# A graph layer on one core: the first part with more gather and result buffers, unrolled groups, and the table fill on ScalarE's queue

## The chip, the cores and the metric

The kernel runs on one core of a Trainium2 chip. The metric is the device time of one execution in microseconds. The profile comes from one execution of its own, so its times are held against its own span, and the result against the median of the runs.

## What is computed

There are 100000 atoms with 128 features in float32, and 25000 edges sorted by target atom `src`, with 64 attributes each and a source atom `dst`. With ssp(v) = softplus(v) - ln 2:

```python
xa = ssp(x)
g = rbf @ W_k2f
xi = ssp(xa @ W_i + b_i)
xj_feat = ssp(xa @ W_j + b_j)
pxj = g * xj_feat[idx_j]
xj = jax.ops.segment_sum(pxj, idx_i, num_segments=n_atoms)
m = xi + xj
for l in range(W_res1.shape[0]):
    y = ssp(m)
    m = m + (ssp(y @ W_res1[l] + b_res1[l]) @ W_res2[l] + b_res2[l])
m = ssp(m)
return u * x + (m @ W_out + b_out)
```

The result is the layer norm of x plus that value. In the call, `idx_i` is the kernel's `src` (where messages are summed) and `idx_j` its `dst` (whose row of x is read).

## The kernel before

The kernel has two parts, and the second can start only when the last message has been added to a table in DRAM, `message_sums` (`acc` in the code, about 51 MB).

The **first part** walks over 49 steps, one pair of 1024-atom groups and one group of 512 edges in each. For the atoms of a step it computes `xi` and stores it to DRAM (`store_xi`, L310); for the edges it gathers the x rows of `dst`, computes the messages, sums those with equal target inside the group by a comparison matrix (`same`, L764) and matmuls (L998) into `comb` (L773), and adds the 512 rows to the table.

- *SP* (L249) issues all plain DMAs from one queue in program order: indices, first loads, weights, then in `around` (L331) the next half of x (`next_x`, L319, which waits until the buffer has been transposed), the store of `xi`, and the attributes and target indices of an edge group (`next_edges`). The table must hold its start value before anything is added: `fill_table` (L315) writes it in 36 chunks, twelve ahead of each of the first three calls of `around`.
- *POOL* (L407) issues the indirect DMAs. `gather` (L431) copies four columns of indices to `dst_now`, waits for the copy and issues four gathers of 128 rows into one of two buffers `xe`. Its `step` (L444) waits until PE has transposed edge group g (`s_xT`), gathers group g + 1, then waits for the table, for `comb` of group g - 2 and for the landing of all earlier scatters (`s_sc`), and issues four scatters with addition (L459).
- *PE*, *ACT* and *DVE* run the step in four units of 512 atoms, each with its share of the edge work. PE transposes x (L940) and multiplies (L928), ACT takes exp and ln, DVE caps and moves. An edge group is spread over three steps: transposes of the gathered rows at step g (L968), attributes and products at g + 1, summing and `comb` at g + 2. `edges` (L234) drives this: the first two and the last three calls of `step` are written out and the others stand in a hardware loop over pairs of steps.
- Before the first step PE and DVE work out the biases of both parts. That of the first part is ready after L689, then a chain of small operations follows for the second (L695 to L716), and PE waits for `s_bias` at L921.

The **second part** (`softplus`, `layer`, `add_x`, `normalise`) takes 49 pairs through the residual layers. It starts with `load_xj` at L363, behind the wait for all scatters (L362).

The order of each engine's work is written out by hand; there is no planner.

## Time and profile before

| | |
|---|---|
| Median of 3 runs | 2415.85 us |
| Lowest, highest | 2413.06, 2416.81 us |
| Span of the profiled execution | 2422.8 us |
| Instructions in it | 40512 |
| PE, DVE, ACT, POOL busy | 84%, 71%, 83%, 73% |
| Moved by DMA | 406.44 MB |

The profiled execution is 7 us over the median. A busy share is a mean over the whole span, and the two parts of the kernel differ, so the table by stretches says more than these shares. In a timeline each row has the start in us, the duration in us, engine, line, operation and tiles, and in square brackets the idle time of the engine just before it with what ended it; "issue" there means that the profile shows nothing that was waited for.

### The profile page before, as it was taken

Reading aid. Unit: us, or ns where it says so; the run is one execution under the profiler, and the core shown is the slowest. Engines: PE = TensorE matmul, PEld = TensorE weight load, DVE = VectorE, ACT = ScalarE, POOL = GpSimd, SP = SyncE. Lnnn points to the kernel's source line nnn. Section 1 sums busy time; section 2 is a strip of 40 time slices with the busy share of each in tenths; the row PEclk is TensorE's granted clock in tenths of the full one; section 3 lists DMA queues with packets and bytes.
Section 4 is the critical chain, followed back from the end, with each engine's and each line's share of the span. In section 5 each row is a group of like instructions: output and inputs, shape, how many; then the busy total and the mean of one; then the engine's idle time right before and its main releaser. Section 6 shows DMA issues by size and latency. Waiting matters only on the chain.

```text
span 2422.8 us, 40512 instructions
## 1 busy us (share of the span) xinstructions
PE 2031.6 (84%) x9092; PEld 1235.6 (51%) x9187; DVE 1712.8 (71%) x4297; ACT 2011.3 (83%) x3726; POOL 1771.1 (73%) x1931
## 2 busy tenths in 40 slices
PE   2338888888878769999999999999999999999995
PEld 1337778888877634444444444444444444444442
DVE  2236676666766547777777788877777777777885
ACT  1236777777776569999999999999999999999995
POOL 3027777777777648888888788888888888888876
PEclk8679998899998889999999999999999999999998
DMA  9988787777887733333333333333333333333331
GB/s 341 425 333 210 207 215 208 205 196 209 213 210 196 178 110 131 128 128 128 127 138 133 135 139 137 132 139 139 139 139 139 135 130 127 128 126 133 139 130 61
DMA packets 160414, 406.44 MB, mean 168 GB/s; under 512 B 43848, under 2 KB 71246, under 8 KB 155790
## 3 DMA queue, kind: packets, MB, share of 16 engines
q1 hardware_dynamic: 125902, 380.55, 43.6%
q0 software_dynamic: 34496, 25.72, 7.8%
q8 instruction: 5, 0.08, 0.0%
q14 instruction: 11, 0.09, 0.0%
HBM read 238.69 MB, written 167.51 MB: 168 GB/s over the span
## 4 chain that ended last, share of the span: by engine, by line
ACT 36%; PE 19%; issue 7%; DVE 2%; POOL 1%; ACTq 1%; POOLq 0%; DVEq 0%
ACT e L637 19%; ACT t L642 17%; PE ps L1033 8%; PE ps L1042 7%; PE ps L1022 4%; DVE uf L816 1%; ACTq L635 1%; POOL z L506 0%; POOL xj_nat L485 0%; POOL rstd L495 0%; POOL message_sums L459 0%; DVE z L841 0%; DVE stats L850 0%; DVE mv L859 0%; POOLq L76 0%
## 5 line engine op out<-in xcount | busy, mean ns | idle before, releaser
L1033 PE MATMUL ps<-ug,w 128*128 128x512 f32 x2352 | 1160.5, 616 | 96.2 <-DVE ug L816 96.1
L816 DVE SCALAR_TENSOR_TENSOR ug<-t,ps 128x512 f32<-128x512 f32 x1176 | 763.7, 686 | 239.6 <-ACT t L642 220.1
L637 ACT ACTIVATE e<-ps 128x512 f32<-128x512 f32 x1372 | 796.7, 658 | 67.5 <-PE ps L1022 36.6
L642 ACT ACTIVATE t<-e,expb 128x512 f32<-128x512 f32 x1176 | 813.0, 772 | 0.0
L1033 PEld LDWEIGHTS ps<-ug,w 128*128 128x128 f32 x2352 | 393.7, 189 | 793.1 <-DVE ug L816 643.5
L459 POOL DMA_INDIRECT message_sums<-comb,rows x196 | 314.8, 1606 | 196.9 <-issue 139.0
L485 POOL TENSOR_TENSOR xj_nat<-xj_nat,xi_nat 128x1024 f32<-128x1024 f32 x98 | 231.8, 2366 | 255.1 <-DMA xi_nat<-atom_layer_results 249.8
L506 POOL TENSOR_SCALAR z<-z,rstd,shift 128x128 f32<-128x128 f32 x784 | 338.1, 448 | 20.8 <-POOL shift L501 20.8
L567 ACT ACTIVATE e<-ps 128x512 f32<-128x512 f32 x196 | 117.6, 600 | 241.1 <-PE ps L928 174.7
L729 DVE SCALAR_TENSOR_TENSOR z<-t,ps 128x512 f32<-128x512 f32 x196 | 134.5, 686 | 205.7 <-ACT t L574 154.4
L437 POOL DMA_INDIRECT xe<-in_x_dram,dst_now x196 | 194.9, 994 | 87.4 <-issue 44.7
L940 PE MATMUL ps<-ident,x_nat 128*128 128x128 f32 x784 | 128.1, 289 | 128.7 <-DMA x_nat<-in_x_dram 90.9
L470 POOL TENSOR_TENSOR x_nat<-x_nat,u 128x1024 f32<-128x1024 f32 x98 | 229.9, 2368 | 6.5 <-DMA x_nat<-in_x_dram 6.5
L477 POOL TENSOR_TENSOR x_nat<-x_nat,brow 128x1024 f32<-128x1024 f32 x98 | 230.9, 2380 | 0.0
L928 PEld LDWEIGHTS ps<-wi,ug 128*128 128x128 f32 x1568 | 218.2, 202 | 9.0
L928 PE MATMUL ps<-wi,ug 128*128 128x128 f32 x1568 | 217.1, 284 | 5.1 <-issue 1.3
L1042 PEld LDWEIGHTS ps<-wo,uf 128*128 128x128 f32 x1568 | 190.3, 192 | 24.3 <-issue 22.9
L1042 PE MATMUL ps<-wo,uf 128*128 128x128 f32 x1568 | 199.1, 275 | 0.3 <-DVE uf L816 0.2
L816 DVE SCALAR_TENSOR_TENSOR uf<-t,ps 128x512 f32<-128x512 f32 x196 | 127.2, 688 | 87.8 <-ACT t L642 87.8
L850 DVE BATCH_NORM_STATS2 stats<-z 128x6 f32<-128x128 f32 x784 | 169.3, 279 | 0.0
L940 PEld LDWEIGHTS ps<-ident,x_nat 128*128 128x128 f32 x784 | 97.7, 150 | 136.6 <-DMA x_nat<-in_x_dram 56.2
L495 POOL TENSOR_TENSOR rstd<-veps,minus_half 128x8 f32<-128x8 f32 x98 | 160.9, 1642 | 7.7
(96 smaller groups left out, 2232.1 us busy)
## 6 DMA issues: line engine op xcount, KB each, us to landing
x_nat<-in_x_dram SPq DMA_DIRECT2D x196, 512.0 KB
message_sums<-start_rows SPq DMA_DIRECT2D x36, 1408.0 KB
atom_layer_results<-z SPq DMA_DIRECT2D x98, 512.0 KB
xi_nat<-atom_layer_results SPq DMA_DIRECT2D x98, 512.0 KB, 4.5
xj_nat<-message_sums SPq DMA_DIRECT2D x98, 512.0 KB, 3.5
out_dram<-z SPq DMA_DIRECT2D x98, 512.0 KB, 2.6
srow<-in_src_dram SPq DMA_DIRECT2D x48, 256.0 KB
attr<-in_edge_attr_dram SPq DMA_DIRECT2D x48, 128.0 KB
```

Source lines behind the costliest of these rows:

```text
L459: nc.gpsimd.indirect_dma_start(out=acc, out_offset=bass.IndirectOffsetOnAxis(ap=rows[:, p, j:j + 1], axis=0), in_=comb[:, p, j * F:(j + 1) ...
L470: nc.gpsimd.tensor_tensor(out=x_nat[:, q, :, :], in0=x_nat[:, q, :, :], in1=u1[:, :].unsqueeze(1).to_broadcast((128, TILES, F)), op=ALU.mu ...
L477: nc.gpsimd.tensor_tensor(out=x_nat[:, q, :, :], in0=x_nat[:, q, :, :], in1=brow[:, 2, :].unsqueeze(1).to_broadcast((128, TILES, F)), op=A ...
L485: nc.gpsimd.tensor_tensor(out=xj_nat[:, q, :, :], in0=xj_nat[:, q, :, :], in1=xi_nat[:, q, :, :], op=ALU.add).then_inc(s_add, 1)
L506: last = nc.gpsimd.tensor_scalar(z[:, q, j, :], z[:, q, j, :], rstd[:, q, j:j + 1], shift[:, q, j:j + 1], ALU.mult, ALU.add)
L637: nc.scalar.activation(e[:, q, h * HALF:(h + 1) * HALF], ps[:, lo + h, :], ACT.Exp, **kw).then_inc(s_exp, 1)
L642: nc.scalar.activation(t[:, q, h * HALF:(h + 1) * HALF], e[:, q, h * HALF:(h + 1) * HALF], ACT.Ln, bias=one).then_inc(s_log, 1)
L816: nc.vector.scalar_tensor_tensor(out=target[:, q, half], in0=t[:, q, half], scalar=CAP, in1=ps[:, lo + h, :], op0=ALU.min, op1=ALU.max).th ...
L928: last = nc.tensor.matmul(o[:, j * F:(j + 1) * F], tiles[:, j * 128:(j + 1) * 128], w, start=False, stop=True, skip_group_check=True)
L940: last = nc.tensor.transpose(ps[:, 4 + b, j * 128:(j + 1) * 128], x_nat[:, u // 2, 4 * b + j, :], ident[:, :])
L1033: nc.tensor.matmul(ps[:, lo + h, :], w, ug[:, q, h * HALF:(h + 1) * HALF], start=bool(s % 2), stop=True, skip_group_check=not s % 2).then_ ...
L1042: last = nc.tensor.matmul(ps[:, 4 * q + 2 + h, j * F:(j + 1) * F], uf[:, q, c * 128:(c + 1) * 128], wo[:, :], start=True, stop=True)
```

## The change

- `edges` is a plain Python loop, so the 49 steps of all engines are written out, with no hardware loop in the first part.
- There are 24 buffers for gathered rows. Ten are of their own; fourteen lie in tiles of the second part (`xj_nat`, `xi_nat`, `uf`, half of `ug`), and the first load of `xi` for the second part waits until the last gathered group has been transposed. `comb` and `rows` have 20 buffers.
- POOL issues gather g for all 49 groups and, from g = 38 on, scatter g - 38 behind it. Gather g waits for the transposes of group g - 24. Indices are read from `dst_i` in place.
- An edge of a group is numbered by partition first, so that attributes come in rows of 1 KB. The target indices are written once as floats to DRAM (`source_rows`) and broadcast from there.
- The 36 fills are issued on ACT's queue, three in each of the first twelve steps.
- The bias chain of the second part runs on PE and DVE after the last step of the first.

```diff
+    GATHERED = 24
+    HELD = 20
+    AHEAD = 38
...
-        def edges(engine, step):
-
-
-            step(0, 0, True, False, False)
-            step(0, 1, True, True, False)
-            with engine.Fori(1, EGROUPS // 2) as k:
-                step(k, 0, True, True, True)
-                step(k, 1, True, True, True)
-            k = EGROUPS // 2
-            step(k, 0, True, True, True)
-            step(k, 1, False, True, True)
-            step(k + 1, 0, False, False, True)
+        def edges(step):
+
+            for g in range(EGROUPS + 2):
+                step(g, g < EGROUPS, 1 <= g <= EGROUPS, g >= 2)
...
+            def load_attr(g):
+                n = 128 if g < EGROUPS - 1 else TAILP
+                sp.dma_start(attr[0:n, g % 2, :], edge_attr[g * EG:g * EG + n * ET, :]
+                             .rearrange("(p j) c -> p (j c)", j=ET)).then_inc(s_la[g % 2], 16)
+
+            def load_srow(g):
+                sp.dma_start(srow[:, g % 2, :], src_rows[g:g + 1, :].to_broadcast((128, EG))).then_inc(s_la[g % 2], 16)
...
-            load_edges(0, 0, 0)
             load_x(0, 0)
             load_x(0, 1)
-            load_edges(1, 0, 1)
+            load_attr(0)
+            load_attr(1)
...
-            def fill_table(first, end):
-                with sp.Fori(first, end) as c:
-                    sp.dma_start(acc_chunks[:, bass.ds(c * (CROWS * F), CROWS * F)], start_rows[:, :]).then_inc(s_filled, 16)
-
...
+            def next_edges(g):
 
                 sp.wait_ge(s_aT, g - 1)
+                load_attr(g)
                 sp.wait_ge(s_same, g - 1)
-                load_edges(g, None, p, tail)
-
-            def around(g, p, base, tail=False):
-
-                next_x(g, base, 0)
-                if not (isinstance(g, int) and g < 2):
+                load_srow(g)
+
+            sp.wait_ge(s_cdve, 1)
+            sp.dma_start(src_rows, irow_f[0:EGROUPS, 1, :, :].rearrange("g j p -> g (j p)")).then_inc(s_scr, 16)
+            sp.wait_ge(s_scr, 16)
+            load_srow(0)
+            load_srow(1)
+
+            for g in range(1, EGROUPS):
+                next_x(g, 0)
+                if g >= 2:
                     store_xi(g - 2, 1)
-                next_x(g, base, 1)
+                next_x(g, 1)
                 store_xi(g - 1, 0)
-                if not (isinstance(g, int) and g < 2):
-                    next_edges(g, p, tail)
-
-
...
-            def gather(g, p):
-
-                nc.gpsimd.tensor_copy(dst_now[:, p, :], dst_i[:, bass.ds(g * ET, ET)]).then_inc(s_now, 1)
-                pool.wait_ge(s_now, g + 1)
+            def gather(g):
+
+                slot = g % GATHERED
+                if g >= GATHERED:
+                    pool.wait_ge(s_xT, g - GATHERED + 1)
+                    pool.sem_inc(s_pass, 1)
+                for j in range(ET):
+                    nc.gpsimd.indirect_dma_start(
+                        out=xe[slot][:, j * F:(j + 1) * F], out_offset=None, in_=x,
+                        in_offset=bass.IndirectOffsetOnAxis(ap=dst_i[:, j, g:g + 1], axis=0)
+                    ).then_inc(s_ga[slot], 16)
+
+            def scatter(c):
+
+                slot = c % HELD
+                if c == 0:
+                    pool.wait_ge(s_filled, 16 * CCHUNKS)
+                pool.wait_ge(s_comb, c + 1)
+                if c > 0:
+                    pool.wait_ge(s_sc, 16 * ET * c)
                 pool.sem_inc(s_pass, 1)
                 for j in range(ET):
                     nc.gpsimd.indirect_dma_start(
-                        out=xe[:, p, j, :], out_offset=None, in_=x,
-                        in_offset=bass.IndirectOffsetOnAxis(ap=dst_now[:, p, j:j + 1], axis=0)
-                    ).then_inc(s_ga[p], 16)
-
-            gather(0, 0)
-
-            def step(k, p, front, mid, back):
-                g = 2 * k + p
-                if front and not (isinstance(k, int) and k == EGROUPS // 2):
-
-                    if not (isinstance(g, int) and g == 0):
-                        pool.wait_ge(s_xT, g)
-                    gather(g + 1, (p + 1) % 2)
-                if back:
-                    c = g - 2
-                    pool.wait_ge(s_filled, 16 * CCHUNKS)
-                    pool.wait_ge(s_comb, c + 1)
-                    if not (isinstance(c, int) and c == 0):
-                        pool.wait_ge(s_sc, 16 * ET * c)
-                    pool.sem_inc(s_pass, 1)
-                    for j in range(ET):
-                        nc.gpsimd.indirect_dma_start(
-                            out=acc, out_offset=bass.IndirectOffsetOnAxis(ap=rows[:, p, j:j + 1], axis=0),
-                            in_=comb[:, p, j * F:(j + 1) * F], in_offset=None,
-                            compute_op=ALU.add).then_inc(s_sc, 16)
-
-            edges(pool, step)
+                        out=acc, out_offset=bass.IndirectOffsetOnAxis(ap=rows[:, slot, j:j + 1], axis=0),
+                        in_=comb[:, slot, j * F:(j + 1) * F], in_offset=None,
+                        compute_op=ALU.add).then_inc(s_sc, 16)
+
+            for g in range(EGROUPS + AHEAD):
+                if g < EGROUPS:
+                    gather(g)
...
-            pool.wait_ge(s_bias, 1)
             for i in range(2):
                 for q in range(2):
                     add_sums(i, q)
                 if i == 0:
+                    pool.wait_ge(s_bias, 1)
                     for q in range(2):
                         times_u(0, q)
...
+            def fill_table(c):
+                act.dma_start(acc_chunks[:, c * CROWS * F:(c + 1) * CROWS * F], start_rows[:, :]).then_inc(s_filled, 16)
 
...
+                    if u < 3 and 3 * g + u < CCHUNKS:
+                        fill_table(3 * g + u)
...
+                        if c >= HELD:
+                            dve.wait_ge(s_sc, 16 * ET * (c - HELD + 1))
+                        nc.vector.tensor_copy(comb[:, c % HELD, :], ps[:, 3, :]).then_inc(s_comb, 1)
...
+                        if m >= HELD:
+                            dve.wait_ge(s_sc, 16 * ET * (m - HELD + 1))
+                        nc.vector.tensor_tensor(out=rows[:, m % HELD, :], in0=sel[:, :], in1=dump_f[:, :],
+                                                op=ALU.add).then_inc(s_rows, 1)
...
-            for c in range(2 * NRES):
-
-                pe.wait_ge(s_less, c + 1)
-                w = w2[:, c // 2, :] if c % 2 else w1[:, c // 2, :]
-                nc.tensor.matmul(ps[:, 7, c:c + 1], w, less[:, c:c + 1], start=True, stop=True).then_inc(s_bps, 1)
-            pe.wait_ge(s_less, 1 + 2 * NRES)
-            nc.tensor.matmul(ps[:, 7, 256:384], dmat[:, :], wo[:, :], start=True, stop=True)
-
-            nc.tensor.matmul(ps[0:1, 7, 384:512], amax[:, :], ident[:, :], start=True, stop=True).then_inc(s_bps, 1)
-            pe.wait_ge(s_bias, 1)
+            pe.wait_ge(s_rowb, 1)
...
+                        pe.wait_ge(s_ga[g % GATHERED], 16 * ET * (g // GATHERED + 1))
+                        if g >= 2:
...
+            edges(step)
             pe.wait_ge(s_comb, EGROUPS)
             pe.wait_ge(s_PU, UNITS * PAIRS)
+            for c in range(2 * NRES):
+
+                pe.wait_ge(s_less, c + 1)
+                w = w2[:, c // 2, :] if c % 2 else w1[:, c // 2, :]
+                nc.tensor.matmul(ps[:, 7, c:c + 1], w, less[:, c:c + 1], start=True, stop=True).then_inc(s_bps, 1)
+            pe.wait_ge(s_less, 1 + 2 * NRES)
+            nc.tensor.matmul(ps[:, 7, 256:384], dmat[:, :], wo[:, :], start=True, stop=True)
+
+            nc.tensor.matmul(ps[0:1, 7, 384:512], amax[:, :], ident[:, :], start=True, stop=True).then_inc(s_bps, 1)
+            pe.wait_ge(s_bias, 1)
+
 
             def layer(i, s, q):
```

## Rows read from the trace of the kernel before

**Rows 1.** The page: its span and its chain by engine.
```profile
span 2422.8 us, 40512 instructions
...
ACT 36%; PE 19%; issue 7%; DVE 2%; POOL 1%; ACTq 1%; POOLq 0%; DVEq 0%
```

**Rows 2.** Table by stretches: from:to, length, busy by engine (instructions), PEclk, DMA share, GB/s.
```profile
20.00:34.00 14.00, 6.05 (x20) 4.53 (x20) 6.16 (x26) 0.00 (x0) 1.57 (x2) 1.00 1.01 425
60.00:120.00 60.00, 21.30 (x141) 20.01 (x144) 14.05 (x33) 16.93 (x33) 4.00 (x5) 0.65 1.01 425
163.00:814.00 651.00, 540.48 (x4008) 520.98 (x4097) 450.11 (x1035) 466.56 (x896) 476.22 (x404) 0.93 0.79 208
...
841.00:851.00 10.00, 4.47 (x20) 4.28 (x20) 1.88 (x3) 0.00 (x0) 6.24 (x4) 0.67 0.32 34
...
860.00:2422.00 1562.00, 1426.64 (x4704) 656.33 (x4704) 1213.00 (x3136) 1498.99 (x2744) 1243.91 (x1470) 0.99 0.35 130
```

**Rows 3.** Timeline of all engines, 841 to 862 us: the last two scatter groups.
```profile
841.53 1.55 POOL L459 DMA_INDIRECT message_sums<-comb,rows  x1 [7.42 <-DMA message_sums<-comb,rows]
...
851.31 1.55 POOL L459 DMA_INDIRECT message_sums<-comb,rows  x1 [2.63 <-DMA message_sums<-comb,rows]
...
860.29 0.80 SPq L302 DMA_DIRECT2D xj_nat<-message_sums  x2
```

**Rows 4.** DMA: queues (packets, MB, share of 16 engines' span), and one issue.
```profile
q0 software_dynamic: 34496, 25.72, 7.8%
q8 instruction: 5, 0.08, 0.0%
q14 instruction: 11, 0.09, 0.0%
...
message_sums<-start_rows SPq DMA_DIRECT2D x36, 1408.0 KB
```

**Rows 5.** Timeline of ACT, 76 to 165 us.
```profile
113.02 0.60 ACT L567 ACTIVATE e<-ps 128x512 f32<-128x512 f32 x1 [34.74 <-PE ps L928]
...
160.71 0.60 ACT L567 ACTIVATE e<-ps 128x512 f32<-128x512 f32 x1 [36.33 <-PE ps L928]
```

**Rows 6.** Timeline of PE, 160 to 178 us: transposes of edge groups 3 and 4.
```profile
163.08 0.60 PE L968 MATMUL ps<-ident,xe 128*128 128x128 f32 x4
...
175.75 0.60 PE L968 MATMUL ps<-ident,xe 128*128 128x128 f32 x4
```

**Rows 7.** Timeline of POOL, 207 to 224 us: one step, the middle operations left out.
```profile
209.18 0.77 POOL L433 COPY dst_now<-dst_i 128x4 int32 x1
210.82 1.03 POOL L437 DMA_INDIRECT xe<-in_x_dram,dst_now  x1 [0.88 <-POOL dst_now L433]
...
215.94 1.62 POOL L459 DMA_INDIRECT message_sums<-comb,rows  x1 [0.30 <-issue]
...
221.61 1.55 POOL L459 DMA_INDIRECT message_sums<-comb,rows  x1 [0.30 <-issue]
222.59 0.76 POOL L433 COPY dst_now<-dst_i 128x4 int32 x1
```

**Rows 8.** Timeline of all engines, 400 to 432 us: a gather and PE's wait for it.
```profile
415.91 0.95 POOL L437 DMA_INDIRECT xe<-in_x_dram,dst_now  x1 [0.30 <-issue]
...
420.63 1.12 PE L968 MATMUL ps<-ident,xe 128*128 128x128 f32 x4 [3.43 <-DMA xe<-in_x_dram,dst_now]
```

**Rows 9.** Timeline of all engines, 0 to 75 us: the bias chain and PE's first transposes.
```profile
25.70 0.06 DVE L695 MEMSET bias<- 128x1 f32 x1
...
34.86 1.97 PE L940 MATMUL ps<-ident,x_nat 128*128 128x128 f32 x8 [0.87 <-DVE flag L716]
```

More of the change, by code:

```diff
@@ L578, in edge_x_exp @@
                 act.wait_ge(s_xT, g + 1)
-                if not (isinstance(g, int) and g == 0):
+                if g > 0:
                     act.wait_ge(s_ln, g)
@@ L584, in edge_x_ln @@
                 act.wait_ge(s_ex, g + 1)
-                if not (isinstance(g, int) and g == 0):
+                if g > 0:
                     act.wait_ge(s_xa, g)
```

303 lines of the change are left out of this document (140 added, 163 removed).

## Prediction

> **What bounds the kernel now.** I read the chain of waits first. It is mostly the scalar engine [rows 1], and the table by stage says where: from 860 us on, ACT is busy 1499 of 1562 us [rows 2]. The diff does not touch that stage, so its 1562 us stay, and everything is decided before 860 us, at the instant when SP issues the first read of the message table, 860.29 us [rows 3]. That read waits for the last scatter.
>
> The first part has two halves. Until about 160 us the table is filled: 36 writes of 1408 KB, issued by SP in three runs of twelve [rows 4], with the DMA engines full [rows 2]. SP's queue is in order, so the x loads stand behind the fill and ACT idles 34.7 and 36.3 us for it [rows 5]; groups 0 to 3 need 163 us [rows 6]. After that 45 steps take 651 us [rows 2], 14.5 us each. No compute engine is full: per step PE is busy 540.5 / 45 = 12.0 us, ACT 10.4, DVE 10.0. The engine without slack is POOL. In its timeline one step is a copy, a gap, four gathers, four scatters: from 209.18 to the next copy at 222.59, 13.4 us [rows 7], and where PE stands idle it waits for the gather, e.g. 3.43 us [rows 8]. A step whose gather is ready takes 163.08 to 175.75, 12.7 us [rows 6]. The rest is the loop PE to POOL to PE: a gather is only issued when its one free buffer has been transposed, and behind the scatters of another group.
>
> **The change, part by part.** *POOL's steps.* In place indices remove the copy and the gap before the first gather: 210.82 - 209.18 = 1.6 us each. Four gathers take 215.94 - 210.82 = 5.1 us, four scatters 222.59 - 215.94 less the overlap of the copy, about 7.5 us [rows 7]; together 12.6 us. 24 gathers now need no transposes at all: 24 x 5.1 = 122 us from 10 us on, beside the fill, where POOL had nothing to do (4 us busy of 60) [rows 2]. Then gathers follow PE. Scatter 0 stands in program order behind gather 38, which waits for the transposes of group 14. Call that instant T. From there POOL alternates gather and scatter up to gather 48, which waits for group 24; after that 38 groups of scatters follow with no gather between.
>
> *T.* PE starts earlier: the chain of residual biases leaves its way, so 26 us (DVE's first residual step 25.70) instead of 34.86 [rows 9]. A group's three fills now stand on ACT's queue in 12 steps. Their DMA time does not go away: 1.442 MB at 425 GB/s, 3.39 us each [rows 2], 122 us. A step's own transfers: 0.79 of 14.5 us = 11.4 us of DMA [rows 2], of which gathers and scatters are 7.8% of 2422.8 us / 49 = 3.9 us [rows 4]. Scatters alone show 0.32 of 10 us = 3.1 to 3.2 us a group [rows 2], which leaves 0.8 for a gather and 7.5 for x, first-layer results, attributes and source rows. Attributes in 1 KB instead of 256 byte rows take a quarter of the packets of a 128 KB transfer; I give them 0.1 us: 7.4 us. Up to T the DMA engines owe 122 + 14 x 7.4 + 38 x 0.8 = 256 us. By 26 us they have done some 10 of it, so a full queue gives 26 + 246 = 272 us; steps 12 and 13 have no fill and run at the compute pitch, not at the DMA's 8.2 to 9, about 4 us each: T = 280 us. The low end is 265, with 7 us more of the fill done before 26 us. The high end is a fill that overlaps no step: 26 + 14 x 12.6 + 122 = 324 us. I stay near the low end, since the windows inside today's fill show the DMA share at 1.01 [rows 2] whenever transfers are queued. ACT now issues the fills itself; it idles in that half, and its exps wait for x anyway.
>
> *From T to the last scatter.* Ten more steps at the larger of POOL's 12.6 and PE's 12.7 us: 280 + 126 = 406. Gather 48: 411. Then 38 intervals from the start of scatter group 10 to that of group 48. An interval is issue time plus the wait for the landing of the group before. Without load it is 851.31 - 841.53 = 9.8 us, of which 2.63 is that wait, so issue is 7.15 [rows 3]. Today the gathers stand in this gap and hide it. Under load the wait is not shown directly. Its bounds are 2.63 below and 7.42 above, the wait while x and first-layer results of the next stage were loaded in one burst [rows 3]. The nearest row is the gather for which PE waits at 420.63: it was issued until 416.86, 3.77 us before [rows 8]. I take 3.3 us, between the idle row and that one: 10.5 us. Compute ends near 280 + 35 x 12.6 = 721 us, which is 29 intervals on; the last 9 are unloaded: 411 + 29 x 10.5 + 9 x 9.8 = 804, and the last group takes 860.29 - 851.31 = 9.0 us: **813 us**.
>
> *What hides the rest.* The held results never block DVE: at T + 126 us scatter 10 is issued and compute has 22 results, 12 held of 20, and the backlog falls after that, since 10.5 is less than 12.6. The residual biases (25.70 to 34.86 us today, 9 us) now follow the last edge group on PE and DVE at 721 us, under 80 us of scatters; if those ended with compute, these 9 us would be on the path. The source rows go through DRAM once on SP, behind the weights and before PE starts. Unrolling changes no arithmetic.
>
> 813 against 860.3 is 47 us less. The profiled execution has a span of 2422.8 us, the median of the runs is 2415.85, 7 us less; the same difference gives a span of 2376 and a median of **2369 us**.
>
> **Two rules of the notes.** The row of the unloaded scatter shows 2.63 us of idle time before the next issue [rows 3]. The Trainium skill, "DMA: Bandwidth & Descriptors", section "Anatomy of one DMA - SWDGE (gpsimd) path", puts the fixed cost of such a transfer at about 2.0 us whatever the load. By it the loaded intervals would be about 9.2 us and the median some 38 us lower, 2331; the trace speaks against it, and the sum keeps its own figure.
>
> The DMA share of the fill is already 1.01 [rows 2]. The Trainium skill, "Trainium Kernel Development and Optimization", section "Key Constraints", says that queues of several engines run on the same 16 DMA engines and that issuing from more of them saves only issue time. By that rule the ACT queue brings nothing, which is the rival on the fill below.
>
> **The rivals.** *Scatters land as fast as unloaded.* 29 intervals at 9.8 instead of 10.5 us: 20 us less, 2349. For it: the 2.63 us is the one clean row. Against: DMA then carries 7.4 / 12.6 + 3.1 / 10 = 0.9 of its time.
>
> *The scatters' landings become the bound, slower.* PE is no longer held back by gathers, so x and first-layer traffic comes faster, and each scatter group, read-modify-write, has to land before the next is issued, with nothing between. Break even is where 29 intervals take 860.3 - 411 - 9 - 88 = 352 us, 12.1 each, a wait of 5.0 us. At 5.6, halfway between 3.77 and 7.42: 12.75 us, 65 us more than forecast, 2434.
>
> *The fill does not overlap* (x loads still queue against fill packets): T = 324, all later times 44 us later, 2413, no change.
>
> *It does not free the steps*: the 14.5 us have another cause than the gather, e.g. the loop of PE, ACT and DVE. Then T is 4 us and the ten steps 19 us later, 2392. Against: the 12.7 us step [rows 6].
>
> *Code.* The first part is unrolled over 49 steps; instruction queues moved only 0.17 MB so far [rows 4], and will move more. No row prices a stall; one per two steps at the 3.43 us of a waited-for landing [rows 8] over 24 steps up to gather 48 would be 41 us: 2410.
>
> **How the numbers follow.** Forecast 0.42; fast landings 0.22; slow landings 0.12; fill 0.10; steps not freed 0.10; code 0.04. The first two and the unfreed steps are faster, 0.74. Fill and code are priced at their ends; halfway they are still faster, so they give 0.04 more to faster, 0.08 to no change and 0.02 to slower. What a measurement can tell is 0.2%, 5 us. Faster 0.78, same 0.08, slower 0.14. The range goes from fast landings with T = 265 (2334) up to the fill's and the code's case with some more, 2420; beyond it lie most of the slow landings.
>
> **What would show it.** POOL: gathers of groups 0 to 23 without gaps from 10 to about 135 us, first scatter near 285, from near 410 on scatters alone with starts of groups 10.5 us apart, 9.8 at the end. ACT: no idle time over 20 us during the fill, steps there near 20 us, later 12.6. PE: no wait for gathered rows. The table is read at 813 us, while PE's first part ends near 721. DMA share near 0.9 after 285 us. The prediction is wrong if PE's steps stay at 14.5 us, if T is past 300, or if the mean scatter interval is outside 9.8 to 12.

## The result and the profile after

| | before | after |
|---|---|---|
| Median | 2416.33 us of 4 runs (2413.06 to 2416.86) | 2395.58 us of 4 runs (2392.74 to 2396.82) |
| Ratio | | 0.9916, 95% interval 0.9902 to 0.9930 |
| Span of the profiled execution | 2422.8 us | 2394.8 us |
| SP reads the message table | 860.29 us | 836.40 us |

The change makes the kernel 20.7 us faster, where 47 were forecast: the direction was right, the size was less than half. One correction to the text ahead of the prediction first: the edges are sorted by the source atom `dst`, whose row is gathered, and not by the target `src`. Targets come in random order, so any two edge groups can add to the same table row, and the wait for a landing can't be spared by the order of the edges. No number of the prediction rests on it.

The page of the kernel after (POOL busy, granted clock and DMA share in 40 slices, then the queues), which answers to [rows 1, 4]:

```profile
span 2394.8 us, 38125 instructions
...
POOL 7762377555556658888778888888888878888876
PEclk9888999999965599999999999999999999999998
DMA  8999899999943323333333333333333333333331
...
q0 software_dynamic: 34496, 25.72, 7.5%
q10 hardware_dynamic: 5184, 51.91, 5.4%
q8 instruction: 38, 0.62, 0.1%
q14 instruction: 42, 0.34, 0.0%
...
ACT 36%; PE 19%; issue 7%; DVE 2%; POOL 1%; ACTq 1%; POOLq 0%; DVEq 0%
```

The shares of the chain are those of [rows 1]: ACT in the second part is as dominant as it was. The code queues carry 0.96 MB against 0.17, and the fill (q10) has its own queue. The table by stretches (columns as in [rows 2]):

```profile
60.00:120.00 60.00, 37.56 (x246) 35.70 (x249) 29.64 (x69) 29.15 (x56) 45.38 (x48) 0.83 1.02 405
282.00:413.00 131.00, 130.06 (x1064) 127.50 (x1081) 118.96 (x274) 121.79 (x238) 104.27 (x80) 1.00 0.98 265
430.00:570.00 140.00, 139.00 (x1141) 136.40 (x1159) 127.74 (x293) 130.47 (x255) 77.91 (x50) 1.00 0.93 250
680.00:820.00 140.00, 3.07 (x10) 2.09 (x10) 2.22 (x12) 0.21 (x1) 88.85 (x58) 0.50 0.30 26
836.00:2394.00 1558.00, 1426.88 (x4704) 656.58 (x4704) 1212.73 (x3136) 1498.73 (x2744) 1243.05 (x1470) 0.99 0.35 131
```

The fill now overlaps compute (PE busy 37.6 of 60 us, against 21.3). From 282 to 570 us PE has almost no gaps. But from 680 to 820 us PE is busy 3 of 140 us: compute has ended and the chip waits for POOL. What POOL does from 282 us on explains the end of the first part (start, duration, engine, line, operation, idle time before it):

```profile
281.94 1.35 POOL L419 DMA_INDIRECT xi_nat<-in_x_dram,dst_i  x1 [5.93 <-PE ps L950]
287.33 1.64 POOL L434 DMA_INDIRECT message_sums<-comb,rows  x1 [0.31 <-issue]
295.22 1.03 POOL L419 DMA_INDIRECT xi_nat<-in_x_dram,dst_i  x1 [0.30 <-DMA message_sums<-comb,rows]
301.23 1.62 POOL L434 DMA_INDIRECT message_sums<-comb,rows  x1 [1.18 <-issue]
...
413.19 1.02 POOL L419 DMA_INDIRECT xe_own<-in_x_dram,dst_i  x1 [0.30 <-issue]
420.01 1.62 POOL L434 DMA_INDIRECT message_sums<-comb,rows  x1 [1.73 <-issue]
...
578.04 1.55 POOL L434 DMA_INDIRECT message_sums<-comb,rows  x1 [3.51 <-issue]
589.78 1.55 POOL L434 DMA_INDIRECT message_sums<-comb,rows  x1 [4.22 <-issue]
...
665.53 1.55 POOL L434 DMA_INDIRECT message_sums<-comb,rows  x1 [2.63 <-issue]
680.06 1.55 POOL L434 DMA_INDIRECT message_sums<-comb,rows  x1 [7.41 <-issue]
689.68 1.55 POOL L434 DMA_INDIRECT message_sums<-comb,rows  x1 [2.49 <-issue]
...
827.43 1.55 POOL L434 DMA_INDIRECT message_sums<-comb,rows  x1 [2.47 <-issue]
```

These rows are the first operation of a group. Gather 38 goes at 281.94 and scatter group 0 at 287.33. Up to 420.01 (group 10) each scatter group shares POOL with a gather; from there 38 intervals follow with no gather in them. The idle time in the brackets is the wait for the landing of the group before; the profile itself calls it "issue", and e4 below shows what it is. For groups 11 to 32, beside compute, it is 2.6 to 5.8 us, 3.9 us in the mean; after compute it is mostly 2.5 us, apart from the 7.41 at 680.06. SP follows the last group:

```profile
836.40 0.80 SPq L294 DMA_DIRECT2D xj_nat<-message_sums  x2
```

So the instant of the table read can be split, for every kernel here, as the table of the experiments does: start of scatter group 0 + 48 mean intervals + 8.8 to 9.0 us for the last group. This holds by the way the mean is taken and is no theory; what has to be explained is the start and the interval. Before: 157.0 + 48 x 14.46 + 9.0 = 860.3. After: 287.3 + 48 x 11.25 + 9.0 = 836.4. The change gives 154 us in the intervals and takes 130 in the start.

### The profile page after: what moved, and what is told of

Same layout as the page of the kernel before. It is cut to its first block, busy times and chain, and to the rows that moved or that the text cites. A ratio compares the mean times of both kernels' runs of the same rounds, so it can differ in the third digit from the quotient of the medians.

```text
span 2394.8 us, 38125 instructions
## 1 busy us (share of the span) xinstructions
PE 2000.1 (84%) x9118; PEld 1212.1 (51%) x9191; DVE 1713.8 (72%) x4299; ACT 2006.3 (84%) x3726; POOL 1751.3 (73%) x1881
## 4 chain that ended last, share of the span: by engine, by line
ACT 36%; PE 19%; issue 7%; DVE 2%; POOL 1%; ACTq 1%; POOLq 0%; DVEq 0%
ACT e L622 19%; ACT t L627 17%; PE ps L1024 8%; PE ps L1033 7%; PE ps L1013 4%; DVE uf L806 1%; ACTq L620 1%; POOL message_sums L434 0%; POOL z L485 0%; POOL xj_nat L464 0%; POOL rstd L474 0%; DVE stats L840 0%; DVE z L831 0%; DVE mv L849 0%; POOLq L80 0%
## 5 line engine op out<-in xcount | busy, mean ns | idle before, releaser
L434 POOL DMA_INDIRECT message_sums<-comb,rows x196 | 309.9, 1581 | 186.0 <-issue 185.1
L464 POOL TENSOR_TENSOR xj_nat<-xj_nat,xi_nat 128x1024 f32<-128x1024 f32 x98 | 231.9, 2367 | 255.0 <-DMA xi_nat<-atom_layer_results 249.9
L485 POOL TENSOR_SCALAR z<-z,rstd,shift 128x128 f32<-128x128 f32 x784 | 338.0, 448 | 21.3 <-POOL shift L480 21.3
L1013 PE MATMUL ps<-ident,xj_nat 128*128 128x128 f32 x784 | 114.5, 283 | 167.2 <-POOL xj_nat L464 157.3
L449 POOL TENSOR_TENSOR x_nat<-x_nat,u 128x1024 f32<-128x1024 f32 x98 | 229.9, 2369 | 6.4 <-DMA x_nat<-in_x_dram 6.4
L1013 PEld LDWEIGHTS ps<-ident,xj_nat 128*128 128x128 f32 x784 | 86.8, 142 | 217.0 <-issue 157.5
```

Source lines behind the costliest of these rows:

```text
L434: nc.gpsimd.indirect_dma_start(out=acc, out_offset=bass.IndirectOffsetOnAxis(ap=rows[:, slot, j:j + 1], axis=0), in_=comb[:, slot, j * F:( ...
L449: nc.gpsimd.tensor_tensor(out=x_nat[:, q, :, :], in0=x_nat[:, q, :, :], in1=u1[:, :].unsqueeze(1).to_broadcast((128, TILES, F)), op=ALU.mu ...
L464: nc.gpsimd.tensor_tensor(out=xj_nat[:, q, :, :], in0=xj_nat[:, q, :, :], in1=xi_nat[:, q, :, :], op=ALU.add).then_inc(s_add, 1)
L485: last = nc.gpsimd.tensor_scalar(z[:, q, j, :], z[:, q, j, :], rstd[:, q, j:j + 1], shift[:, q, j:j + 1], ALU.mult, ALU.add)
L1013: last = nc.tensor.matmul(ps[:, lo + h, j * 128:(j + 1) * 128], xj_nat[:, q, 4 * h + j, :], ident[:, :], is_transpose=True, start=(j == 0) ...
```

## The experiments

"Theory A" is the prediction's structure with the sizes measured above: the chain of scatters sets the end, its start is that of gather 38 or, where that comes later, the end of the fill, and an interval is issue time plus a landing wait that plain DMA traffic beside it lengthens. Each ratio is to runs of the kernel before that were made together with those of the kernel in the row; the medians of these runs lie between 2412 and 2417 us, so medians in different rows compare to a few us.

| kernel | median us | ratio, interval | start | mean interval | table read |
|---|---|---|---|---|---|
| after | 2395.6 | 0.9916 [0.9902, 0.9930] | 287.3 | 11.25 | 836.4 |
| e1_ahead35 | 2372.2 | 0.9825 [0.9806, 0.9844] | 255.0 | 11.44 | 813.0 |
| e2_fill6 | 2410.4 | 0.9986 [0.9977, 0.9996] | 301.7 | 11.26 | 851.1 |
| e3_fill6_ahead30 | 2341.3 | 0.9701 [0.9683, 0.9720] | 208.8 | 11.72 | 780.3 |
| e4_two_tables | 2274.4 | 0.9424 [0.9399, 0.9449] | 288.6 | 8.71 | 715.4 |
| e5_pool_order | 2398.2 | 0.9937 [0.9920, 0.9955] | 158.3 | 13.87 | 832.8 |
| e6_fill_on_sp | 2424.3 | 1.0040 [1.0026, 1.0055] | 311.5 | 11.25 | 860.4 |
| e7_fill_on_sp_ahead27 | 2337.2 | 0.9679 [0.9663, 0.9695] | 191.1 | 11.93 | 772.5 |
| e8_fill12_ahead27 | 2337.0 | 0.9679 [0.9663, 0.9695] | 188.5 | 11.97 | 771.7 |
| e9_half_gathers | 2308.8 | 0.9558 [0.9523, 0.9594] | 188.4 | 11.55 | 751.7 |
| e10_pool_order_copy | 2432.3 | 1.0081 [1.0064, 1.0098] | 158.2 | 14.63 | 869.4 |
| e11_attr_256 | 2397.0 | 0.9939 [0.9922, 0.9957] | 283.5 | 11.23 | 831.2 |

### Where the scatter chain starts

*e1: the distance alone.*

```diff
-    AHEAD = 38
+    AHEAD = 35
```

> Only the distance in POOL's program order changes: scatter c stands behind gather c + 35 instead of c + 38. Theory A (the end of the first part is the start of the scatter chain plus its intervals; nothing else is on that path): the table is full at 251 us, so scatters start at 252 to 255 us instead of 287; three more pairs alternate at about 13 us instead of 10.7, so the table is read near 808 to 812 us instead of 837, and the time falls by 25 to 29 us, to about 2369. Theory B (the DMA engines' traffic sets the end): the traffic is the same, the intervals grow by what the start gains, time unchanged within 5 us of 2396.

The start is 32.3 us earlier, three more scatter groups share POOL with a gather (48 x 0.19 = 9 us), and the end comes 23.4 us earlier. Theory A asked for a table read at 808 to 812 us and got 813.0; theory B, an unchanged time, is out. The distance of 38 costs time. The start is no longer that of the gather here: POOL waits another 7 us for the table to be full.

```profile
242.89 1.35 POOL L419 DMA_INDIRECT xj_nat<-in_x_dram,dst_i  x1 [19.85 <-PE ps L950]
...
255.01 1.63 POOL L434 DMA_INDIRECT message_sums<-comb,rows  x1 [7.03 <-DMA message_sums<-start_rows]
```

*e2 and e3: the fill done in six steps, then with a distance of 30.*

```diff
-                    if u < 3 and 3 * g + u < CCHUNKS:
-                        fill_table(3 * g + u)
+                    for f in range(2):
+                        if u < 3 and 2 * (3 * g + u) + f < CCHUNKS:
+                            fill_table(2 * (3 * g + u) + f)
```

> Only the pace of the fill changes: six chunks in each of the first six steps on ACT's queue instead of three in each of twelve. Theory A: scatter 0 still stands behind gather 38, which waits for the transposes of group 14; the DMA work up to there is the same, so that instant stays at 282 us and the time stays within 5 us of 2396. Rival (the pace of the fill is what sets the end, by itself): the table is full near 200 us instead of 251, and the time falls by 30 us or more.

> Six chunks a step and scatter c behind gather c + 30. Theory A: both together let the chain start near 205 us; 19 pairs at about 12.9 us and 30 single intervals at about 10.9 us follow, the table is read near 785 us, the time is about 2345. Theory B (DMA traffic): about the time of the kernel with the distance of 35 alone, or of the changed kernel, since the traffic is the same.

e3 came out within 5 us of theory A (start 208.8, table read 780.3, time 2341). e2 did not: it is 15 us slower than after, not within 5; its rival, 30 us faster, is further off. Intervals are the same; gather 38 goes at 296.3 us instead of 281.9. The stretch 200 to 250 us, e2 first and after second:

```profile
200.00:250.00 50.00, 39.19 (x299) 38.22 (x303) 35.09 (x81) 34.66 (x68) 12.54 (x12) 0.86 0.68 220
```

```profile
200.00:250.00 50.00, 31.80 (x233) 30.27 (x235) 28.62 (x68) 28.66 (x55) 12.35 (x12) 0.86 0.97 389
```

With the fill in front, the DMA engines stand at 0.68 afterwards, and from 218 us on its steps already run at 11.0 us; spread over twelve steps the fill uses that room. Pacing is thus worth 15 us at this distance.

*e6, e7, e8: the queue of the fill.* In e6 and e7 SP issues the fills again, twelve ahead of each of its first three steps; e7 and e8 have a distance of 27, and e8 has twelve fills a step on ACT's queue. The core of e6:

```diff
+            sp.wait_ge(s_start, 1)
             for g in range(1, EGROUPS):
+                if g < 4:
+                    for c in range((g - 1) * CCHUNKS // 3, g * CCHUNKS // 3):
+                        sp.dma_start(acc_chunks[:, c * CROWS * F:(c + 1) * CROWS * F], start_rows[:, :]).then_inc(s_filled, 16)
                 next_x(g, 0)
...
-                    if u < 3 and 3 * g + u < CCHUNKS:
-                        fill_table(3 * g + u)
```

> Only the fill is put back on SP's queue, twelve chunks ahead of each of the first three steps; distance 38. Theory A: group 3 starts near 163 us as in the kernel before, eleven steps at about 11.3 us lead to gather 38 near 288 us, 6 us later than with the fill on ACT's queue, so the time is 2396 to 2405. Rival (the stalls of 35 us that the fill on SP makes are paid in full): some 30 us or more over 2396.

> Fill on SP as in the kernel before, and scatter c behind gather c + 27. Theory A: the table is full near 160 us, gather 27 waits for the transposes of group 3 near 163 us, so scatters start near 168 us; 22 pairs at 13.0 us, then 27 single intervals at 10.9 us, the table is read near 757 us and the time is about 2317. Theory B (the DMA engines are the next bound): the table cannot be read before about 780 us, since from there the share of DMA time is at 0.95 and over.

> Twelve chunks in each of the first three steps on ACT's queue, and scatter c behind gather c + 27. It differs from the kernel with the fill on SP and the same distance only in the queue. Theory A (the queue does not matter, the instant when the table is full does): same time within 10 us, about 2317. Rival (x loads beside the fill instead of behind it let the steps go on, and the separate queue is worth its 20 us or more): time under 2300.

e6 loses 29 us against after, so the rival, the stalls paid in full, is right and theory A (at most 2405) is not. PE of e6 shows where, two waits that answer to those of ACT in [rows 5]:

```profile
125.73 1.12 PE L920 MATMUL ps<-ident,x_nat 128*128 128x128 f32 x4 [42.75 <-DMA x_nat<-in_x_dram]
...
177.30 1.12 PE L920 MATMUL ps<-ident,x_nat 128*128 128x128 f32 x4 [38.33 <-DMA x_nat<-in_x_dram]
```

e7 and e8 differ in the queue alone and take the same time (0.2 us). That doesn't show that the queue does nothing, for their starts wait for different things. First POOL of e7, whose gather 27 has to wait for the transposes of group 3, then POOL of e8, whose gather 27 comes 27 us earlier and whose first scatter then waits for the fill:

```profile
185.72 1.35 POOL L423 DMA_INDIRECT xe_own<-in_x_dram,dst_i  x1 [40.30 <-PE ps L948]
...
191.11 1.64 POOL L438 DMA_INDIRECT message_sums<-comb,rows  x1 [0.30 <-issue]
```

```profile
158.97 1.35 POOL L419 DMA_INDIRECT xe_own<-in_x_dram,dst_i  x1 [13.56 <-PE ps L951]
...
188.45 1.64 POOL L434 DMA_INDIRECT message_sums<-comb,rows  x1 [24.39 <-issue]
```

In both the DMA engines stand at 1.01 to 1.02 from 60 to 150 us, and the chain can start only when that work is nearly done. The steps do gain by the separate queue: the transposes of group 14 come at 305.66 us in e7 and at 295.43 in e8.

```profile
305.66 0.60 PE L948 MATMUL ps<-ident,xi_nat 128*128 128x128 f32 x4
```

```profile
295.43 0.60 PE L951 MATMUL ps<-ident,xi_nat 128*128 128x128 f32 x4
```

With a distance of 27 these 10 us are not used; with 38 gather 38 stands behind just that group. Of e6's 29 us, 15 are reached with six fills a step on ACT's queue (e2). For the other 14 no run changes the queue alone at the distance of 38, but e2 has group 14 at 294.9 us, as early as e8 with twelve fills a step, and e6 has it at 304.7: the traces put some 10 us on the queue and none on twelve against six.

Theory A was too hopeful for e7 by 20 us: its start, 191.1, is 23 us later than expected; theory B, no table read before about 780 us, failed too (772.5). Group 3 is transposed at 184 us, against 163.08 before [rows 6]. e5 below has the same fill on SP and the same code but only two buffers, and has group 3 at 164.4 us: the 24 groups of gathers that share the DMA engines with the fill cost these 20 us.

### Whether the order on POOL is worth anything

*e5: the order of before.* Gather g + 1, then scatter g - 2, with two buffers; the fill as before on SP. Left of the change: unrolled steps, indices in place, 1 KB rows, target indices from DRAM, 20 result buffers, the late bias chain.

```diff
-    GATHERED = 24
+    GATHERED = 2
...
-    AHEAD = 38
+    AHEAD = 3
```

> The changed kernel with POOL's program order and buffers of the kernel before (two buffers for gathered rows, gather g + 1 behind the transposes of group g, then scatter g - 2) and with the fill on SP in three runs of twelve as before. What stays of the change: unrolled steps, indices in place, attributes in 1 KB rows, target indices from DRAM, the bias chain moved behind the first part. Theory A (these parts matter little; the order of gathers and scatters is the change): the earlier start gives 9 us and the copy's gap some 0.5 us in each of 45 steps, together 30 us at the very most: table read between 830 and 851 us, time 2390 to 2405. Rival (the distance of 38 brings nothing against the plain order once the copy is gone): the time is at or below that of the changed kernel, 2396.

2398.2 against 2395.6: no difference that can be told from the spread of e5's runs (2395.1 to 2404.3). The time lies in theory A's range and just over the rival's bound, so it does not choose between the two texts; but what the rival says, that the change's order and fill bring nothing over the plain order, is what was measured. The start is 129 us earlier and each interval 2.6 us longer, 48 x 2.62 = 126: the two cancel.

The nothing is made of two parts. e6 differs from e5 in the order and the buffers of gathered rows alone, and is 26 us slower (2424.3); after differs from e6 in the fill alone, and is 29 us faster. Taken by itself, the order with its distance of 38 is a loss. POOL of e5:

```profile
305.61 1.02 POOL L423 DMA_INDIRECT xe_own<-in_x_dram,dst_i  x1 [0.31 <-issue]
...
313.99 1.62 POOL L438 DMA_INDIRECT message_sums<-comb,rows  x1 [3.39 <-DVE comb L738]
...
321.97 1.02 POOL L423 DMA_INDIRECT xe_own<-in_x_dram,dst_i  x1 [0.30 <-issue]
...
327.15 1.62 POOL L438 DMA_INDIRECT message_sums<-comb,rows  x1 [0.30 <-issue]
```

313.99 to 327.15 is one interval of 13.2 us with no landing wait in it: the gather covers it. The earlier one waits 3.39 us for `comb`, so the loop through PE and DVE still costs something here. What a distance takes out of the chain is this loop and the issue time of the gathers done before it, some 5.2 us each; what it puts in are landing waits of 3.9 us and a later start. At a distance of 27 that is a gain: e7, with the fill on SP as here, is 61 us faster than e5.

*e10: the index copy back in e5*, with its wait and one semaphore operation more than the kernel before has.

```diff
+                nc.gpsimd.tensor_copy(dst_now[:, g % 2, :], dst_i[:, :, g]).then_inc(s_now, 1)
+                pool.wait_ge(s_now, g + 1)
+                pool.sem_inc(s_pass, 1)
...
-                        in_offset=bass.IndirectOffsetOnAxis(ap=dst_i[:, j, g:g + 1], axis=0)
+                        in_offset=bass.IndirectOffsetOnAxis(ap=dst_now[:, g % 2, j:j + 1], axis=0)
```

> The kernel with POOL's old order, and the copy of the four indices with its wait put back ahead of each gather. Theory A (the copy is what the 45 steps of 14.5 us had over the 14.0 us without it): steps of 14.4 to 14.5 us again, 20 us more than without the copy, 2418. Rival (the gain of the plain order comes from unrolling and the earlier start): within 5 us of 2398.

```profile
300.00 0.78 POOL L424 COPY dst_now<-dst_i 128x4 int32<-128x4 int32 x1
...
301.65 1.04 POOL L428 DMA_INDIRECT xe_own<-in_x_dram,dst_now  x1 [0.86 <-POOL dst_now L424]
```

The copy takes 1.65 us a step, 79 us of POOL in 48 steps, and costs 34 to 36 us of time (each interval is 0.76 us longer). It has the direction of theory A and more than its size. It is also 18 us slower than the kernel before, from which it differs by the written out steps, the buffers of results, the rows of attributes, the way of the target indices, the place of the bias chain and that semaphore operation; which of these it is was not separated. So the 34 us are the copy's price in e5's order, and not a measured share of what the change gained.

*e9: half a gather behind each scatter group.* 28 groups of gathers first, fill at twelve a step on ACT's queue, then two of the four gather DMAs behind each scatter group.

```diff
-                for j in range(ET):
+                for j in tiles:
...
-            for g in range(EGROUPS + AHEAD):
+            for g in range(28):
+                gather(g)
+            for c in range(EGROUPS):
+                scatter(c)
+                g = 28 + c // 2
                 if g < EGROUPS:
-                    gather(g)
-                if g >= AHEAD:
-                    scatter(g - AHEAD)
+                    gather(g, (2 * (c % 2), 2 * (c % 2) + 1))
```

> Twelve chunks in each of the first three steps on ACT's queue; POOL issues 28 gathers ahead, then two of a gather's four indirect DMAs behind every scatter group instead of all four behind some of them. Theory A (a scatter group costs its issue time plus the landing wait, and 2.5 us of gathers fit into that wait of 3.7 to 4 us for nothing): scatters start at 188 us as in the kernel with twelve chunks and distance 27, 42 intervals of 11.2 us and 6 of 9.8 us follow, the table is read near 727 us instead of 772, the time is about 2293. Theory B (DMA share, 0.95 there, is the bound by now): the intervals grow to 12 us, the table is read at 760 us or later, time 2325 or more.

```profile
504.76 1.63 POOL L434 DMA_INDIRECT message_sums<-comb,rows  x1 [1.47 <-issue]
...
512.41 1.02 POOL L419 DMA_INDIRECT xi_nat<-in_x_dram,dst_i  x1 [0.30 <-issue]
513.73 0.98 POOL L419 DMA_INDIRECT xi_nat<-in_x_dram,dst_i  x1 [0.30 <-issue]
515.51 1.63 POOL L434 DMA_INDIRECT message_sums<-comb,rows  x1 [0.79 <-issue]
```

Two gather DMAs (2.6 us) fit mostly into the landing wait. The interval shown, 10.75 us, is one of the short ones; the 42 with half a gather in them take 10.2 to 13.5 us, 11.73 in the mean, where after pays 11.16 without any gather. So 0.6 of the 2.6 us are paid, not nothing, as theory A has it. With 2308.8 us (runs from 2300.6 to 2316.8; the profile is of the slowest), 87 us under after, it is the fastest kernel here that computes everything, and it lies between the two theories. The engines have little room left from 188 to 660 us: PE is busy 99% of it and the DMA share is 0.96. Which of the two holds the intervals above theory A's 11.2 is not shown.

```profile
188.00:660.00 472.00, 467.83 (x3822) 458.57 (x3884) 428.22 (x980) 439.91 (x857) 337.74 (x241) 1.00 0.96 261
```

*e11: attributes in rows of 256 bytes again*, four DMAs for one.

```diff
-                sp.dma_start(attr[0:n, g % 2, :], edge_attr[g * EG:g * EG + n * ET, :]
-                             .rearrange("(p j) c -> p (j c)", j=ET)).then_inc(s_la[g % 2], 16)
+                for j in range(ET):
+                    sp.dma_start(attr[0:n, g % 2, j * K:(j + 1) * K], edge_attr[g * EG:g * EG + n * ET, :]
+                                 .rearrange("(p j) c -> p j c", j=ET)[:, j, :]).then_inc(s_la[g % 2], 16)
```

> The changed kernel with the attributes of an edge group loaded as four DMAs of 256 byte rows instead of one of 1 KB rows. All theories: at most 0.2 us of DMA time a step, so scatter 0 at most 3 us later and the time within 5 us of 2396; if the small rows hurt the landing of scatters, the loaded intervals grow over 11.2 us and the time with them.

1.4 us over after, with runs from 2393 to 2413: no difference that can be measured. This part is worth nothing that shows here.

### What a landing costs, and why it is longer beside compute

*e4: two tables.* Odd groups add to a second table that nothing reads, so the result lacks their messages, and a group waits only for the group before the last.

```diff
-                if c > 0:
-                    pool.wait_ge(s_sc, 16 * ET * c)
+                if c > 1:
+                    pool.wait_ge(s_sc[c % 2], 16 * ET * (c // 2))
...
-                        out=acc, out_offset=bass.IndirectOffsetOnAxis(ap=rows[:, slot, j:j + 1], axis=0),
+                        out=(acc, acc_odd)[c % 2], out_offset=bass.IndirectOffsetOnAxis(ap=rows[:, slot, j:j + 1], axis=0),
```

> Scatters of odd groups go to a second table that nobody reads, so their messages are left out of the result; in exchange each scatter group waits only for the landing of the group before last. Everything else, the traffic too, is that of the changed kernel. It measures the wait for landings by itself. Theory A: the single intervals shrink from 10.7 us to the issue time of about 7.4 us, the start stays at 287 us, the table is read near 287 + 11 x 12.9 + 38 x 7.4 = 710 us and the time is about 2270. Theory B (DMA traffic or POOL's issue slows by what the wait loses): intervals stay above 9.5 us and the table is read after 790 us.

```profile
485.99 1.56 POOL L436 DMA_INDIRECT message_sums_odd<-comb,rows  x1 [0.30 <-issue]
493.43 1.55 POOL L436 DMA_INDIRECT message_sums<-comb,rows  x1 [0.30 <-issue]
500.86 1.55 POOL L436 DMA_INDIRECT message_sums_odd<-comb,rows  x1 [0.30 <-issue]
```

The wait is gone (0.30 us of idle time) and a group takes 7.43 us. The table read moves from 836.4 to 715.4: landing waits are 121 us of the kernel after, and what is left of these intervals is issue time. Theory A's 710 was near; theory B, no read before 790, is out.

*e12 to e16: traffic taken away.* Each kernel moves only an eighth of one or more plain transfers, and leaves the other rows as they are: x (e12), the stores of `xi`, with the second part reading x in its place (e13), both (e14), these and attributes and target indices from the third step on (e15), the broadcast target indices alone (e16). The edit for x; the others are of the same kind:

```diff
-                load_x(i * PAIR if i < PAIRS - 1 else LAST, q)
+                base = (i * PAIR if i < PAIRS - 1 else LAST) + q * GROUP
+                sp.dma_start(x_nat[0:16, q, :, :], x[base:base + 128, :]
+                             .rearrange("(p j) f -> p j f", j=TILES)).then_inc(s_x[q], 16)
```

> The changed kernel, but from the second step of the first part on only 16 of 128 partitions of x are loaded, so the rest of the atoms keeps the first step's rows: an eighth of the 1 MB a step, some 2.6 us of DMA time less out of 11, with every instruction of the compute engines in place. Theory (the wait for a landing grows with the load on the DMA engines): single intervals beside compute fall from 11.2 us to between 9.8 and 10.3 us, gather 38 comes some 20 us earlier than 282 us, the table is read near 790 us. Rival (it is the compute engines beside it, or POOL's own issue, that stretches the intervals): they stay at 11.0 us or more while compute runs.

> The changed kernel, but only 16 of 128 partitions of the first-layer results are stored to DRAM, and the second part reads rows of x in their place, so its sums are of other numbers; all instructions stay. Theory C (the writes to DRAM hold back the last packets of a scatter): single intervals beside compute fall from 11.2 us to 10.3 us or less, although the DMA share falls no more than it did with less x. Theory D (neither; it is the work of the compute engines or the source rows and attributes): they stay at 11.0 us or more.

> Both: an eighth of x loaded and an eighth of the first-layer results stored in the first part. Theory C, or one by which either stream alone is enough to hold the scatters back: single intervals beside compute at 9.8 to 10.2 us, near the 9.7 us without compute. Theory D: still 11.0 us or more, with the DMA share under 0.5.

> As the kernel with an eighth of x and of the first-layer results, and from the third step on also an eighth of the source rows and attributes, so the later groups' sums are of old rows. Theory E (any plain DMA beside is what delays landings, and the 2 KB broadcast rows of the targets are enough): single intervals beside compute fall to 9.8 to 10.3 us. Theory D (not the DMA traffic, but the engines' work beside): they stay at 10.8 us or more with a DMA share near 0.4.

> The changed kernel with everything as it is, but from the third step on only 16 of 128 partitions receive the broadcast row of targets (256 KB a step become 32 KB), so later groups compare with old rows. Theory F (the broadcast, one DRAM row of 2 KB read 128 times, is what delays landings): single intervals beside compute fall from 11.1 us to 10.3 us or less at a DMA share near 0.87. Theory G (any one of the streams is enough, it takes all of them away to see 10 us): they stay at 10.8 us or more.

| kernel | median us | start | DMA share, 430 to 570 us | interval from gather 48 to 575 us | table read |
|---|---|---|---|---|---|
| after | 2395.6 | 287.3 | 0.93 | 11.33 | 836.4 |
| e16_less_srow | 2382.8 | 276.4 | 0.84 | 11.27 | 820.4 |
| e13_less_xi | 2374.5 | 270.2 | 0.72 | 11.09 | 810.4 |
| e12_less_x | 2364.3 | 255.0 | 0.69 | 11.14 | 802.9 |
| e14_less_x_xi | 2345.3 | 245.8 | 0.51 | 11.00 | 785.2 |
| e15_no_traffic | 2290.8 | 208.7 | 0.43 | 9.99 | 727.1 |

The stretch 430 to 570 us of e14, and below it that of e15 with two of its scatter groups:

```profile
430.00:570.00 140.00, 139.00 (x1138) 136.30 (x1156) 127.14 (x293) 130.54 (x255) 81.56 (x52) 1.00 0.51 84
```

```profile
430.00:570.00 140.00, 140.00 (x1155) 136.29 (x1154) 127.77 (x293) 130.66 (x255) 88.28 (x57) 1.00 0.43 56
```

```profile
479.50 1.56 POOL L437 DMA_INDIRECT message_sums<-comb,rows  x1 [2.64 <-issue]
...
500.51 1.55 POOL L437 DMA_INDIRECT message_sums<-comb,rows  x1 [2.83 <-issue]
```

PE, ACT and DVE are as busy in e15 as in after, and most of its landings take little over the unloaded 2.5 us: it is plain DMA traffic, not the engines' work, that delays them. But the delay isn't in proportion to the amount: from a share of 0.93 down to 0.51 the interval falls by 0.33 us, and the last step, to 0.43, takes 1.0. So none of x, the stores and the broadcast is the cause by itself: theory C (the stores) and theory F (the broadcast) fell, and so did the first theory of e12, by which less x alone would have brought 9.8 to 10.3 us. Theory G, that any one plain stream is enough, agrees with the five, but was not put to the test: e14 still has two full streams, e15 has an eighth of all four and no run has just one. Why the last step does what the others don't stays open.

The start comes earlier with less traffic, by 79 us in e15. Here too the amount is not all: x and `xi` are both 1 MB a step, and less x brings the start forward by 32 us, less `xi` by 17. PE waits for x in the fill, and for the stores it doesn't; that this is the reason is not shown.

## Why the forecast was too large

The measured 2395.6 us lies in the range that the forecast gave, 2334 to 2420, and none of its signs of being wrong occurred: steps of 11.0 us, T at 282, a mean interval of 11.25. What failed is a term of the sum.

1. *The second part stays, and the table read decides*: right. It takes 2394.8 - 836.4 = 1558.4 us against 1562.5; these 4 us nobody forecast, and the other kernels lie between 1558 and 1563.
2. *T, gather 38*: 280 forecast, 281.9 measured. The sum by DMA time owed was good to 2 us. Once ACT has started it has no idle time over 9.4 us in the fill (none over 20 forecast), and gathers 0 to 23 run without gaps from 9.8 to about 130 us.
3. *Ten steps up to gather 48*: 12.6 us each forecast, 13.1 measured, +5.3 us. Then gather 48 takes 6.8 instead of 5.1, +1.7. Over half of it is landing wait: the sum let the gather cover the whole landing, as it does in [rows 7], but at a DMA share of 0.98 five of the ten groups behind a gather wait 0.4 to 1.7 us, e.g. the 1.18 and 1.73 in the rows above, 4.0 us in all over the usual 0.30. The rest is issue time: single operations that take up to 0.4 us longer, as the 1.35 us gather at 281.94.
4. *Single intervals beside compute*: 10.5 forecast, 11.16 measured over the 22 from 420.01 to 665.53. **This is the step that failed**: the wait put in at 3.3 us, between the unloaded 2.63 and the 3.77 of [rows 8], is 3.9, and the issue time put in at 7.15 is 7.25. The nearest row was almost right, and halving the way to the idle row had no reason in the trace. 22 x 0.66 = +14.5 us. The mechanism, a chain of issue and landing wait, held; this term's size did not.
5. *The burst for the second part*, 665.53 to 680.06, has the 7.4 us wait of [rows 3]. It was seen there, used as a bound only, and left out of the sum: 14.5 instead of 10.5 us, +4.0.
6. *End of compute*: 721 forecast, 672 measured, as a step takes 11.0 us and not 12.6 (transposes of edge groups at 501.25 and 512.28 us below). Fifteen intervals are unloaded instead of nine, at 9.82 us: 6 x 0.68 less, 9 x 0.02 more, -3.9 us; else it brings nothing, since POOL alone works on.
7. Sum: 1.9 (T) + 5.3 + 1.7 + 14.5 + 4.0 - 3.9 = 23.5 us, the measured +23.4 to rounding. In the median, 2369 + 23.4 - 4.1 = 2388.3; the missing 7.3 us are that the profiled execution of before stood some 6.5 us above its median and that of after 0.8 below. The spans differ by 28.0 us, the medians by 20.7: a profile taken once can carry this much, and the forecast assumed the same offset on both sides.

The rows for point 6:

```profile
501.25 0.60 PE L950 MATMUL ps<-ident,xj_nat 128*128 128x128 f32 x4
...
512.28 0.60 PE L950 MATMUL ps<-ident,xj_nat 128*128 128x128 f32 x4
```

Of the rivals, *slow landings* had the right mechanism at too high a price (a break-even wait of 5.0, with 5.6 put in; 3.9 measured). *Fast landings* fell, and with it the use of the page's figure: the Trainium skill, "DMA: Bandwidth & Descriptors", section "Anatomy of one DMA - SWDGE (gpsimd) path", with its fixed cost of about 2.0 us, is near the unloaded 2.5 us and not near the 3.9 us beside compute. *The fill does not overlap* fell (T). *Code* fell: 0.96 MB of instructions, and hardly a gap on PE from 282 to 570 us. *It does not free the steps* fell: they take 11.0 us.

Behind the mis-sized terms stands a larger point. e5 shows that the order on POOL, with its distance of 38, and the fill on ACT's queue are together worth 3 us net; in e5's order the copy, its wait and a semaphore operation cost some 34, more than the whole change gained. By itself the order loses 26 us (e5 to e6), and the fill on ACT's queue wins 29 back (e6 to after). The forecast's sum holds both sides, a chain that starts at 280 us instead of 157 and shorter intervals, but it never asked whether a smaller distance would be the better trade. The rule in the Trainium skill, "Trainium Kernel Development and Optimization", section "Key Constraints", that further queues save only issue time, was weighed and set aside. The times of e7 and e8 agree with it, 2337.2 and 2337.0 us with the fill on either queue. The same two traces don't: group 14 is transposed 10 us earlier with the fill on a queue of its own. What helped at 38 was the pacing, 15 us (e2), and, by these traces, the queue with some 10.

## What to carry to other kernels

A chain of transfers that must land one by one is start plus count times interval; price both before pulling work ahead of it, since each gather that has to wait for a buffer delays the start by a step, here 11 us, and gives back 3 (e1), down to the distance at which the end of the fill sets the start (35 here). Put other issues into the landing waits instead: 2.6 us of gathers cost 0.6 there (e9). Where a wait is bounded by an unloaded row and a loaded one, take the loaded row, and put every burst that the profile shows into the sum, not only into the bounds.

## What was not expected of the hardware

- Issue times hardly move: four scatters of 128 rows take 7.12 to 7.52 us (mean 7.25) beside compute at a DMA share of 0.93 and mostly 7.12 to 7.15 without load, four gathers 5.1 to 5.4.
- The wait for a landing is 2.5 us beside nothing and 3.9 us beside plain transfers, and changes little with their amount (11.33 to 11.00 us an interval for shares of 0.93 to 0.51) until all are cut to an eighth (9.99 us at 0.43).
- PE's granted clock was 1.00 (2.4 GHz) from 282 to 570 us, where PE had no gaps, against 0.93 before [rows 2]. Per step PE is busy 10.95 us instead of 12.0; from gather 38 on it bought nothing, as PE was no longer on the path.
